# A new emission order in a transformer layer kernel: producer tails, boundary normalisation and token mix

### What is the reference?

```
xn = layernorm(x)
Q = poincare_fc(xn, z_q, b_q);  K = poincare_fc(xn, z_k, b_k);  V = xn @ w_v.T + b_v
x1 = x + layernorm(softmax(Q K^T / 8) V)
y = layernorm(x1);  yp = y shifted by one token
xr = mu_r*y + (1-mu_r)*yp;   xk = mu_k*y + (1-mu_k)*yp
out = x1 + layernorm(sigmoid(xr @ W_r) * (relu(xk @ W_k)**2 @ W_v))

poincare_fc(x, z, r):      # c = 1
    lam = 2 / (1 - sum(x*x));  zn = norm(z, axis=0);  inner = x @ (z / zn)
    v = 2*zn * arcsinh(lam*inner*cosh(2r) - (lam-1)*sinh(2r))
    w = sinh(v);  return w / (1 + sqrt(1 + sum(w*w)))
```

### Which lines change?

No arithmetic is added or removed; three things are emitted in another order.

1. Producer: steps s1, s2/s3 and s4 of the tails are emitted unit by unit between the chunks of the Q and the K projection; s6 and s7/s8 are joined per unit; `emit_head1` comes behind all of s4 to s8, and `emit_head2` behind the final step of the tails, ahead of the second half of the V projection.
2. Attention: `emit_bndA_v` (reciprocal, four divisions, four pairs of reductions over 128x1024) goes from ahead of round 0 to behind the PSUM copies of round 0.
3. Token mix: the corrections of the first column of each tile go behind both mixes, and the first feed-forward product waits for both mixes and no longer for its own alone.

```diff
+            def fil_q(dc, st=st):
+                if st is not None and dc % 2 == 1:
+                    tails_s1(st, dc // 2)
+
+            def fil_k(dc, st=st):
+                if st is None:
+                    return
+                i = dc // 2
+                if dc % 2 == 1:
+                    if i >= 1:
+                        tails_s4(st, i - 1)
+                    tails_s23(st, i)
+
+            emit_proj("q", 0, fil_q)
+            emit_proj("k", 1, fil_k)
             if st:
-                tails_s1(st)
-            emit_proj("k", 1)
-            if st:
-                tails_s23(st)
-                tails_s4(st)
+                tails_s4(st, 3)
+                tails_s5(st)
+                tails_s678(st)
             hd1 = emit_head1(qb + 1) if qb + 1 < NQB else None
-            if st:
-                tails_s5(st)
-                tails_s6(st)
-            if hd1 is not None:
-                hd = emit_head2(hd1)
-            if st:
-                tails_s78(st)
...
             emit_vproj((0, 1))
             if st:
                 tails_fin(st)
+            if hd1 is not None:
+                hd = emit_head2(hd1)
             emit_vproj((2, 3))
...
-                tk_mix = V(lambda v, b3=b3: v.tensor_add(b3, dv24, b3),
-                           inc=1)
-                cy[key] = tk_mix
...
-                        waits=[cy["mix_r"], tk_wset, pu[dc % 2]],
+                        waits=[cy["mix"], tk_wset, pu[dc % 2]],
...
                 if pr == 0 and pend_b is not None:
                     emit_bndA_y(pend_b)
-                    emit_bndA_v(pend_b)
...
                 if pend_b is not None:
-                    if pr == 1:
+                    if pr == 0:
+                        emit_bndA_v(pend_b)
+                    elif pr == 1:
                         emit_bndB(pend_b)
```

More of the change, by code:

```diff
@@ L498, in tails_mk, with tails_s1 @@
             return {"bnd": bnd, "units": units}
-        def tails_s1(st):
-            for un in st["units"]:
+        def tails_s1(st, idx=None):
+            for un in (st["units"] if idx is None
+                       else [st["units"][idx]]):
                 un["tk"] = V(lambda v, un=un: v.tensor_mul(
@@ L504, in tails_s1, with tails_s23 @@
                     waits=[un["tk"], pc["bh_free"][un["u"]]], inc=1)
-        def tails_s23(st):
-            for un in st["units"]:
+        def tails_s23(st, idx=None):
+            for un in (st["units"] if idx is None
+                       else [st["units"][idx]]):
                 Sc(lambda s, un=un: s.activation(
@@ L513, in tails_s23, with tails_s4 @@
                     inc=1)
-        def tails_s4(st):
-            for un in st["units"]:
+        def tails_s4(st, idx=None):
+            for un in (st["units"] if idx is None
+                       else [st["units"][idx]]):
                 un["tk"] = V(lambda v, un=un: v.tensor_add(
@@ L524, in tails_s5, with tails_s678 @@
                     un["Ah"], un["Ah"], AF.Ln), waits=[un["tk"]], inc=1)
-        def tails_s6(st):
+        def tails_s678(st):
             for un in st["units"]:
@@ L533, in tails_s6 @@
                         waits=[un["tk"]], inc=1)
-        def tails_s78(st):
-            for un in st["units"]:
                 Sc(lambda s, un=un: s.activation(Bh4[un["u"]][:],
@@ L634, in build_nc, with emit_proj @@
             hev_bank = {}
-            def emit_proj(which, wslot, par=par, xnf=xnf, lamb=lamb,
-                          tk_xf_all=tk_xf_all, tk_lam=tk_lam):
+            def emit_proj(which, wslot, filler=None, par=par, xnf=xnf,
+                          lamb=lamb, tk_xf_all=tk_xf_all, tk_lam=tk_lam):
                 cq, sq = (("cqq", "sqq") if which == "q"
@@ L673, in emit_proj @@
                         smcol(sq, dc), None, ALU.add), inc=1)
+                    if filler is not None:
+                        filler(dc)
             def emit_vproj(tts, qb=qb, xnf=xnf, tk_xf_all=tk_xf_all):
@@ L712, in build_nc @@
             st = tails_mk(bnd_p) if bnd_p is not None else None
-            emit_proj("q", 0)
-            if st:
-                tails_s1(st)
-            emit_proj("k", 1)
-            if st:
-                tails_s23(st)
-                tails_s4(st)
-            hd1 = emit_head1(qb + 1) if qb + 1 < NQB else None
-            if st:
-                tails_s5(st)
-                tails_s6(st)
-            if hd1 is not None:
-                hd = emit_head2(hd1)
-            if st:
-                tails_s78(st)
+            def fil_q(dc, st=st):
[11 more added lines that the diff above has]
+            emit_proj("k", 1, fil_k)
+            if st:
+                tails_s4(st, 3)
+                tails_s5(st)
+                tails_s678(st)
+            hd1 = emit_head1(qb + 1) if qb + 1 < NQB else None
             pc["hev"] = [hev_bank[12], hev_bank[13], hev_bank[14],
@@ L746, in build_nc @@
             "x2c": [None, None],
-            "mix": None, "mix_r": None, "v2": None,
-            "ffn_pu": [None, None],
+            "mix": None, "v2": None, "ffn_pu": [None, None],
             "of_free": None, "odma": [None, None], "rfree": None,
@@ L850, in emit_bndD @@
             x1n4 = x1n_fm.rearrange("p (tt c i) -> p tt c i", tt=4, c=NCH)
-            dv8 = dump.bitcast(F32)[:, 0:8]
-            dv24 = dump.bitcast(F32)[:, 8:32].rearrange(
-                "p (a b) -> p a b", a=3)
             tk_mix = None
-            for dst, mu, mum1, key in [(xr_fm, "mur", "murm1", "mix_r"),
-                                       (xk_fm, "muk", "mukm1", "mix")]:
+            for dst, mu, mum1 in [(xr_fm, "mur", "murm1"),
+                                  (xk_fm, "muk", "mukm1")]:
                 d4 = dst.rearrange("p (tt c i) -> p tt c i", tt=4, c=NCH)
@@ L870, in emit_bndD @@
                         ALU.mult, ALU.add), inc=1)
+            dv8 = dump.bitcast(F32)[:, 0:8]
+            dv24 = dump.bitcast(F32)[:, 8:32].rearrange(
+                "p (a b) -> p a b", a=3)
+            for dst, mum1 in [(xr_fm, "murm1"), (xk_fm, "mukm1")]:
+                d4 = dst.rearrange("p (tt c i) -> p tt c i", tt=4, c=NCH)
                 b0 = d4[:, 0:1, :, 0:1].squeeze(3).squeeze(1)
```

### What did one profiled run look like?

The page is one execution under the profiler, slowest core; times in us unless marked ns, Lnnn a source line. Parts: engine busy times, 40 slices in busy tenths (PEclk is TensorE's granted clock), DMA queues, the critical chain, the costliest instruction groups (busy, mean ns, idle before and its releaser), DMA issues.

```text
span 3520.0 us, 27923 instructions; the slowest of 8 cores (3474.2 to 3520.0 us)
## 1 busy us (share of the span) xinstructions
PE 1888.1 (54%) x7360; PEld 583.9 (17%) x7360; DVE 1454.5 (41%) x2455; ACT 1684.8 (48%) x1721; POOL 162.1 (5%) x256
## 2 busy tenths in 40 slices
PE   0454362167587586683414552423767857857704
PEld 0121120011121131130101220200111211212202
DVE  2254544211543544534524544441125346345364
ACT  0243635367557546553102445553766557556501
POOL 0001011100000000000000010001000000000000
PEclk9976676588799788787656785756888978989957
DMA  5412111441323314302152121017223123132121
GB/s 79 103 48 55 30 36 36 89 99 51 76 46 89 77 28 103 77 22 54 24 108 72 48 60 30 21 33 136 67 67 77 40 77 91 40 82 73 26 60 36
DMA packets 325787, 217.11 MB, mean 62 GB/s; under 512 B 276224, under 2 KB 284544, under 8 KB 325632
## 3 DMA queue, kind: packets, MB, share of 16 engines
q1 hardware_dynamic: 287488, 109.87, 14.4%
q0 software_dynamic: 38144, 105.45, 12.4%
HBM read 169.03 MB, written 42.21 MB: 60 GB/s over the span
## 4 chain that ended last, share of the span: by engine, by line
ACT 30%; PE 27%; DVE 22%; DMA 10%; issue 6%; SPq 3%; DVEq 1%; ACTq 1%; POOL 0%; POOLq 0%
ACT pool L1094 18%; PE psc L646 3%; PE psc L937 3%; PE psc L917 3%; PE p_attA L1037 3%; PE psc L681 3%; DMA pool<-s_vaug 3%; DVE dump L371 3%; DVE dump L368 3%; DMA pool<-x 2%; PE psc L1069 2%; PE p_attB L1045 2%; ACT pool L508 2%; ACT pool L537 2%; ACT pool L511 2%
## 5 line engine op out<-in xcount | busy, mean ns | idle before, releaser
L1094 ACT ACTIVATE pool<-psc 128x1024 bf16<-128x1024 f32 x1024 | 1048.9, 1024 | 704.6 <-PE psc L1076 597.2
L1037 PE MATMUL p_attA<-pool 128*65 128x512 bf16 x1024 | 434.6, 424 | 501.2 <-DVE pool L1114 299.9
L1069 PE MATMUL psc<-pool 64*128 64x512 bf16 x1024 | 423.4, 424 | 92.4 <-DMA pool<-s_vaug 92.4
L1045 PE MATMUL p_attB<-pool 128*65 128x512 bf16 x1024 | 432.4, 422 | 0.0
L1076 PE MATMUL psc<-pool 64*128 64x512 bf16 x1024 | 423.7, 424 | 0.0
L1099 DVE CAST pool<-p_attA 1x512 bf16<-1x512 f32 x64 | 43.8, 685 | 862.3 <-PE p_attB L1045 860.5
L461 PE MATMUL psc<-dump,ones_bf 128*128 128x512 bf16 x64 | 35.7, 585 | 437.9 <-DVE dump L455 437.9
L1037 PEld LDWEIGHTS p_attA<-pool 128*65 128x65 bf16 x1024 | 115.0, 112 | 829.7 <-issue 829.7
L681 PE MATMUL psc<-w_sb,pool 128*128 128x512 bf16 x512 | 150.9, 462 | 173.0 <-DVE pool L696 171.8
L896 PE MATMUL psc<-pool,w_sb 128*128 128x512 bf16 x512 | 125.6, 402 | 188.5 <-DVE pool L880 182.5
L1069 PEld LDWEIGHTS psc<-pool 64*128 64x128 bf16 x1024 | 91.3, 94 | 560.9 <-issue 560.9
(11 more groups left out here) (128 smaller groups left out, 2407.4 us busy)
## 6 DMA issues: line engine op xcount, KB each, us to landing
pool<-s_vaug SPq DMA_DIRECT2D x64, 520.0 KB, 4.8
pool<-s_kfm SPq DMA_DIRECT2D x64, 512.0 KB, 3.4
pool<-x POOLq DMA_DIRECT2D x8, 2048.0 KB, 9.2
pool<-x POOLq DMA_DIRECT2D x32, 512.0 KB, 3.9
out<-pool POOLq DMA_DIRECT2D x32, 512.0 KB, 2.9
s_vaug<-pool POOLq DMA_DIRECT2D x32, 260.0 KB, 2.4
s_qfm<-pool POOLq DMA_DIRECT2D x32, 256.0 KB, 4.2
s_kfm<-pool POOLq DMA_DIRECT2D x32, 256.0 KB, 4.4
```

What stands on the lines that cost most here:

```text
L1037: T(lambda t, c=c, po=po, vof=vof: t.matmul(p_attA[0:65, :], vsl[:, vof:vof + 65], PT[:, po:po + 512], start=(c == 0), stop=(c == 15), ski ...
L1045: tk = T(lambda t, c=c, po=po, vof=vof: t.matmul(p_attB[0:65, :], vsl[:, vof + 65:vof + 130], PT[:, po + 512:po + 1024], start=(c == 0), s ...
L1069: T(lambda t, kof=kof, qof=qof, reg=reg: t.matmul(psc[:, reg:reg + 512], Ksl[0:64, kof:kof + 128], Qsl[0:64, qof:qof + QB], start=True, st ...
L1094: lambda s, reg=reg, po=po: s.activation(PT[:, po:po + 1024], psc[:, reg:reg + 1024], AF.Exp, scale=0.125),
```

### What were the times without the change?

| what | value |
| --- | --- |
| time, median of 2 runs | 3495.44 us (3494.75 to 3496.13) |
| profiled execution, its own time | 3521.56 us |
| span of its slowest core, which the trace shows | 3520.0 us |
| TensorE matmul busy | 1888.1 us (54%) |
| VectorE (DVE) busy | 1454.5 us (41%) |
| ScalarE (ACT) busy | 1684.8 us (48%) |
| chain that ended last, by engine | ACT 30%, PE 27%, DVE 22%, DMA 10% |
| first sequence: producer, then attention | about 135 to 660 us, 722 to 1805 us |
| idle of L1037 (first PV matmul of a step) until the copy L1114 | 299.9 us |

### Did it help?

Faster: a run takes 2.8% less time than it did.

The changed kernel takes 3398.51 us (median of 11 runs, 3394.49 to 3427.42) against 3496.6 us before (10 runs). The ratio is 0.9718 with a 95% interval of 0.9693 to 0.9742: faster by 98 us, where 73 us were forecast.

A forecast was written before the change was run, and what follows sets the result against it. No engine limits throughout; in-order queues decide, via VectorE at attention boundaries, mostly ScalarE and VectorE in turn in producer blocks. Copies 75 - mix 48 + producer 46 = 73 us saved: 3422 us, between 3385 and 3465 us.

The forecast's parts named there:

- The copies: Attention block boundaries: normalisation emitted behind round 0's PSUM copies fits under round 1; round 0 falls to 22.6 us, saving 75 us.
- The rival: Normalisation pushes round 1's copies back as far, bare head eats the producer's gain: 3543 us; no chance of its own given.
- 12.5 us saved, at 6 boundaries 75 us: Round 0 at attention block boundaries: 35.1 us should become 22.6 us, the same saving taken at all six.
- The mix: First feed-forward product waits for both mixes: 24 us lost in two drained blocks, 24 us at six other boundaries, 48 together.
- about 4 us show each time: Six non-drained boundaries: both mixes (23.6 us) run under a round whose matmuls last about 19.5 us; 24 us lost in all.
- The producer: Producer blocks: tails about 27 us earlier, less exposed head and V projection; 23 us gained a sequence, 46 in all.

### Why was the prediction right in direction and range, and short in size?

Main cause. The kernel gained 98 us because the four PSUM copies that end round 0 of an attention block no longer stand behind the normalisation of the block before in VectorE's queue. With that move alone the kernel took 3371.11 us against 3490.32 us: 119 us less, more than the whole change. With the producer order alone it took 3439.5 us (51 us less), with the wait of the token mix alone 3573.19 us (74 us more by the ratio of 1.0213). A kernel with the first two and without the last was not run.

The copies. The prediction said that the normalisation, some 18 us of VectorE work, would fit under round 1 and that round 0 would fall to the length of its neighbour. Both held, the fit only just: round 0 is 21.7 to 23.0 us, and round 1 stayed within 0.8 us of what it was. The rival, that the copies of round 1 would be pushed back by as much, did not come true. The normalisation ends 0.9 to 1.9 us ahead of them at the first boundary of a sequence; at the other two it ends 0.1 us ahead and holds them up by about 1 us at most in the changed kernel. The Trainium skill, page "PSUM — Partial Sum Buffer", section "Engine vs sequencer instructions", calls VectorE's queue strictly first in, first out, and the traces agree: at the second boundary of the kernel before, the copy issued behind the normalisation ran 45.1 us after that of the round before, while the kernel with that move alone ran it after 21.7 us.

The size of that term. The step that failed is "12.5 us saved, at 6 boundaries 75 us": the length of one boundary was taken for all six. At the first boundary of a sequence round 0 took 34.4 to 37.0 us, at the four others 45.0 to 46.5 us, so the term is 119 us. At those four there is a feed-forward block to finish as well, and the transposes ahead of the normalisation wait for it because the two share a buffer. With a buffer of its own for the feed-forward output and nothing else changed, the transposes started with the copies, round 0 took 37.8 to 39.5 us there, and the kernel gained about 33 us (ratio 0.9906, 0.9856 to 0.9955). In the changed kernel this wait lies under round 0 but for its last 1 to 2 us, and that is why moving the normalisation gains 22 to 24 us at such a boundary.

The mix. The first feed-forward product now waits for both mixed inputs and no longer for its own. The prediction had 48 us of loss for that, the traces show about 70 us. In the two drained blocks (the last of each sequence, whose feed-forward part runs with no attention round beside it) it was 12.3 us each and not 11.8. At the six other boundaries the second mix was to be covered by the matmuls of round 4 but for some 4 us. The step that failed is "about 4 us show each time": round 5, which begins with the product, grew by 6.6 to 8.1 us at each of the six boundaries. The wait itself was 5.7 us, since the matmuls of round 4 end 18.5 us and not 19.5 us after the copies of round 3 and the mixes take 24.2 us; and TensorE, idle for that long, came back at a granted clock of 0.50, its lower level of 1.2 GHz, so that the first eight matmuls took 3.58 us where they had taken 1.74 us at 1.00. That second part was not in the sum. The Trainium skill, page "TensorE: Matmul & The Clock Gate", section "Wait — 56ns, not 53.3ns?", gives 426.7 ns and 215.7 ns for matmuls of 512 columns at the two levels; here the starts of these matmuls lie 427 ns and 216 ns apart, so the trace agrees with the pair.

The producer. The prediction had 46 us, the measurement is 51 us. The steady blocks (the second and third of a sequence) were right, and in their terms: the arcsinh and sinh steps were to end 27 us earlier and the bare head and the V projection to take 21.5 us of it back; they end 25 to 27 us earlier, and 4.9 to 7.9 us of a block are left where 6 us were forecast. The last block brought 6.7 and 5.7 us and not 8. The first block of a sequence brought 6.3 and 7.2 us and not 3. There the gain is the other place of the head (layer norm and lambda of the next block), which no longer keeps the V projection waiting: with the heads put back and the interleaving kept, the first blocks took 69.6 and 70.1 us, as before, and 62.7 and 63.0 us with the heads moved. In the steady blocks the heads' new place neither gained nor cost (123.8 us on average with the old place, 123.5 us with the new).

The errors partly cancelled: 44 us too little for the copies, some 22 us too little for the loss of the mix, 5 us too little for the producer. That the total came within 25 us is in part luck.

### What carries over to other kernels?

Where one engine both frees an accumulator and does side work, emit what frees the accumulator first, and put side work that waits for a transfer behind it; then measure whether it fits before the next copy is due; here it fitted to within 1 us. Count a wait at every place where it occurs before multiplying: here two of three boundaries per sequence had 10 us more, from a buffer shared with the block before. A wait that leaves TensorE idle can cost the wait and then the slower matmuls behind it, here 5.7 and 1.8 us, so a semaphore wait that covers only what the consumer reads is worth keeping: replacing it alone cost 74 us. Where an engine's work is moved, look in which blocks nothing else hides it: the head gained 6 to 7 us in the block without tails and nothing in the steady ones.

### What had not been expected of the hardware

Behind a hole of 5.8 us in TensorE's work the granted clock was 0.50 over the next 3.6 us, after 0.91 ahead of it; the same product without a hole ahead of it ran at 1.00.

The same eight SBUF transposes of a boundary took 10.2 us on SyncE at a first boundary, 11.7 us (6.82 and 4.85) at a second one of before, and 14.6 us (8.53 and 6.07) when, with a buffer of their own, they ran beside the final step of the feed-forward block and its stores. Whether those stores slow them was not tried alone; but taking away the wait ahead of them gave back only 7 of the 10 us.
